# Attention sum: every fourth low half of the rows is made by DVE and not by POOL

### Which function is being tuned?

```python
ex = jnp.exp(alpha - amax[dst])
denom = jax.ops.segment_sum(ex, dst, num_segments=n)
attn = ex / jnp.maximum(denom[dst], 1e-10)
out = jax.ops.segment_sum(h_src * attn[..., None], dst, num_segments=n)
return out.reshape(n, H * D) + bias          # H = 8 heads, D = 32
...
x = _layernorm(x + out)                       # then x @ weight of 20 relations for layer 4
```

### What does the change do?

Low half m (two steps) with m % 4 = 3 is made by DVE, 103 of 415; it is done after the addition of the step s with s % 8 = 2, for m = s / 2 + 2. DVE counts these on a semaphore of their own, and TensorE waits on the one or the other.

```diff
@@ POOL, weigh
                     for m in (2 * c, 2 * c + 1):
-                        if m < HALVES:
+                        if m < HALVES and m % 4 < 3:
                             low(m)
@@ DVE, attention_sum
+                def row_low(m):
+                    dve.wait_ge(s_split_high, m + 1)
+                    dve.tensor_tensor(s_row_low[m % 8], ring[:, m % 8 * 2:m % 8 * 2 + 2, :], s_row_high[m % 4].bitcast(F32),
+                                      ALU.subtract).then_inc(s_split_fourth, 1)
...
                             if s % CH == CH - 1 and c + 2 < CHUNKS:
                                 mark(c + 2)
+                            if s % 8 == 2 and s // 2 + 2 < HALVES:
+                                row_low(s // 2 + 2)
@@ TensorE, sum_products
                         pe.wait_ge(s_split_high, m + 1)
-                        pe.wait_ge(s_split_low, m + 1)
+                        if m % 4 == 3:
+                            pe.wait_ge(s_split_fourth, m // 4 + 1)
+                        else:
+                            pe.wait_ge(s_split_low, m // 4 * 3 + m % 4 + 1)
```

More of the change, by code:

```diff
@@ L361, in build @@
         s_exp, s_weighed, s_marked, s_done, s_added, s_ln = (sem("s_" + n) for n in ("exp", "weighed", "marked", "done", "added", "ln"))
-        s_split_high, s_split_low = (sem("s_split_" + n) for n in ("high", "low"))
+        s_split_high, s_split_low, s_split_fourth = (sem("s_split_" + n) for n in ("high", "low", "fourth"))
         s_w_high, s_w_low, s_xt_high, s_xt_ready, s_bank_full, s_bank_free = (
```

### Where does the old version spend its time?

One profiled execution on the slowest core, in us unless ns is written; L12 is line 12 of the kernel. 1 busy time (PEld: TensorE's weight loads), 2 busy tenths in 40 slices (PEclk: granted clock), 3 DMA queues, 4 the chain that ended last, 5 costly groups with the idle time before them and its releaser, 6 DMA issues.

```text
span 6086.1 us, 86195 instructions
## 1 busy us (share of the span) xinstructions
PE 4746.9 (78%) x22799; PEld 3457.2 (57%) x22800; DVE 3892.0 (64%) x9628; ACT 1764.7 (29%) x3490; POOL 4018.2 (66%) x3827
## 2 busy tenths in 40 slices
PE   8999789999987777776666666268889887766665
PEld 7888658888864444344444444147777775333333
DVE  6667676655657666666666666866666665755655
ACT  4555315555530000002222222145555551000000
POOL 0000277777747777776777777268989985777776
PEclk9999889999988787887888888679999998767766
DMA  5888746666654444446777777167777774344444
GB/s 233 334 337 348 277 139 231 236 231 227 233 172 115 128 127 128 128 127 207 243 243 243 244 244 245 57 198 243 246 245 252 245 242 148 113 119 119 117 119 113
DMA packets 403055, 1216.64 MB, mean 200 GB/s; under 512 B 128834, under 2 KB 205100, under 8 KB 351717
## 3 DMA queue, kind: packets, MB, share of 16 engines
q1 hardware_dynamic: 248101, 783.55, 35.5%
q0 software_dynamic: 154560, 428.42, 24.6%
HBM read 623.34 MB, written 588.32 MB: 199 GB/s over the span
## 4 chain that ended last, share of the span: by engine, by line
PE 54%; DVE 12%; issue 11%; POOL 9%; DMA 8%; DVEq 3%; SPq 2%; ACT 1%; POOLq 0%; ACTq 0%
PE ps L1717 22%; PE ps L1741 9%; PE ps L1903 7%; PE ps L1675 5%; PE ps L1657 5%; POOL A L720 3%; DMA ring<-rows_dram 3%; POOL ring L720 3%; DVEq L1011 3%; DMA work<-place_dram 2%; DVE A L1046 2%; DVE W L1046 2%; POOL ring_r L737 1%; PE ps L1794 1%; SPq L553 1%
## 5 line engine op out<-in xcount | busy, mean ns | idle before, releaser
L708 POOL DMA_INDIRECT ring<-table,idx x2202 | 2099.9, 954 | 694.4 <-issue 379.7
L1717 PE MATMUL ps<-ring,W 128*128 128x256 f32 x2936 | 1025.6, 467 | 286.0 <-DVE W L1046 147.4
L1717 PEld LDWEIGHTS ps<-ring,W 128*128 128x128 f32 x2936 | 604.0, 226 | 617.6 <-DVE W L1046 300.9
L1717 PE MATMUL ps<-ring,A 128*128 128x256 f32 x1468 | 570.5, 492 | 240.3 <-DVE A L1046 197.1
L1059 DVE TENSOR_TENSOR X<-X,ps 128x256 f32 x1660 | 686.6, 414 | 12.4 <-PE ps L1717 9.9
L1903 PE MATMUL ps<-W_r,work_r 128*128 128x512 f32 x1960 | 619.9, 399 | 0.0
L1394 DVE TENSOR_TENSOR X<-X,ps 128x264 f32 x830 | 353.1, 425 | 334.9 <-PE ps L1885 251.6
L1717 PEld LDWEIGHTS ps<-ring,A 128*128 128x128 f32 x1468 | 284.0, 230 | 491.8 <-DVE A L1046 344.1
L1741 PE MATMUL ps<-W_r,work_r 128*128 128x512 f32 x1568 | 562.9, 441 | 0.0
L733 POOL TENSOR_TENSOR ring<-ring,work 128x1024 f32<-128x1024 f32 x208 | 406.1, 1952 | 236.8 <-DMA ring<-rows_dram 236.6
L1046 DVE TENSOR_SCALAR W<-iota,srcf,norm 128x128 f32<-128x128 f32 x830 | 298.2, 360 | 359.4 <-PE ps L1717 355.6
(11 more groups left out here) (316 smaller groups left out, 9106.8 us busy)
## 6 DMA issues: line engine op xcount, KB each, us to landing
ring<-rows_dram SPq DMA_DIRECT2D x208, 528.0 KB, 5.3
table<-A SPq DMA_DIRECT2D x50, 2048.0 KB, 9.5
table<-A SPq DMA_DIRECT2D x98, 1024.0 KB
table<-X SPq DMA_DIRECT2D x48, 2048.0 KB, 10.6
table<-A SPq DMA_DIRECT2D x49, 1280.0 KB, 5.5
table<-W SPq DMA_DIRECT2D x49, 1280.0 KB, 8.1
rows_dram<-ring SPq DMA_DIRECT2D x52, 1056.0 KB, 4.6
rows_dram<-A SPq DMA_DIRECT2D x52, 1056.0 KB, 4.6
```

The costliest lines, as they stand in the source:

```text
L708: pool.indirect_dma_start(out=f_ring[:, m % NR, :], out_offset=None, in_=src, in_offset=bass.IndirectOffsetOnAxis(ap=idx[:, EDGES + m:EDGE ...
L1717: pe.matmul(ps[:, n % banks, 0:D], marks_[:, n % G, :], rows, start=True, stop=True).then_inc(wk.step_done, 1)
```

### How long did it take before?

| | before |
|---|---|
| median of 3 runs | 6080.79 us (6079.87 to 6081.03) |
| profiled execution's own time | 6088.12 us |
| its span in the trace | 6086.1 us |
| attention sum, L733's first to L737's last start | 3978.7 to 5042.7 us |
| TensorE busy over the whole span | 4746.9 us, 78% |
| DVE | 3892.0 us, 64% |
| POOL | 4018.2 us, 66% |
| ACT | 1764.7 us, 29% |

### Did it help?

Change in run time: +0.39%.

| | before | after |
|---|---|---|
| median | 6081.32 us (10 runs) | 6104.89 us (9 runs) |
| ratio of after to before | | 1.0039, 95% interval 1.0029 to 1.0049 |
| profiled execution's own time | 6088.12 us | 6106.53 us |
| its span in the trace | 6086.1 us | 6104.7 us |
| DVE busy, whole span | 3892.0 us | 3988.5 us |

The kernel is slower by 24 us (18 to 30, the interval times 6081). The profiled pair differs by 18.6 us, and nearly all of it arises in the attention sum: from the first to the last of the 830 steps TensorE took 1063.8 us before and 1081.0 us after, 17.2 us more, by the starts of the high halves' matmuls in the two traces.

The account below looks back on a forecast made before the run. TensorE, 89% busy in the attention sum's middle 900 us, nearly sets the pace, leaving some 97 us idle to win. Terms -15 - 3 + 12 + 3 gave about -3 us: 6078 us, range 6052 to 6102.

Parts of the forecast that it names:

- 18 us saved on POOL: Attention sum: 15 us from low halves leaving the chain plus 3 us from DVE's two-operand work.
- 15 us lost on DVE: Attention sum: 12 us in the row's normalising plus a few us, taken as 3, of late additions.
- the chain of waits: Attention sum: POOL's low halves (L737) were put at 6.7% of the stage's chain, 60 us or 45 subtractions.
- 3 us for DVE meeting a busy POOL less often: DVE's two-operand work, such as L1362 (424 to 1,190 ns), would wait less for POOL: 3 us saved.
- the quarter: Of 45 low-half subtractions on the attention sum's chain, a quarter, 11, could leave: 15 us saved.
- What a subtraction takes on DVE: Each of 103 moved subtractions of 528 columns was estimated at 1.4 us, including 0.75 us of waiting; 145 us in all.
- the row's chain of normalising: Subtractions within the last three steps before it, in a third of 49 windows, lose about 0.7 us: 12 us.
- late additions: DVE's additions in the attention sum that come late were to cost a few us, entered as 3.
- SyncE's path: After normalising, SyncE stores the row and only then issues the next loads; a delay there was to show, 12 us.
- The way to the other side that I named: Each subtraction's 1.4 us reaches additions or row's chain in a third of cases: +48 against 15, 6114 us; slower given 0.28.

Follow-up runs that it names:

- POOL's relief alone: Against the kernel before: low halves with m % 4 = 3 not made, TensorE multiplies the high half twice, DVE's load unchanged; 6071.1 us, ratio 0.9974.
- the four other kernels of the experiments: DVE subtraction cut to 8 columns 6084.66 us; DVE subtractions only behind steps 8 to 16 6100.37, only behind 0 to 7 6089.42; those 54 low halves unmade 6082.4.
- two mirrored kernels: Against the kernel before, DVE makes low halves only behind steps 8 to 16 (54), 6100.37 us, or only behind steps 0 to 7 (49), 6089.42 us.

### Why was the prediction wrong?

The forecast was 6078 us, 3 us faster, as the sum of 18 us saved on POOL and 15 us lost on DVE, with 6102 us as the upper end. Measured were 6104.89 us, 24 us slower. The main cause: DVE's 103 added subtractions cost some 40 us, not 15. With them alone, and POOL still making every low half, the kernel was 41 us slower (30 to 51); with POOL's relief alone it was 16 us faster (10 to 21). The two add up to 25 us slower, against 24 measured.

- What POOL's relief is worth. I took a quarter of its low halves on the chain of waits, 11 of 45, for 15 us, and 3 us for DVE meeting a busy POOL less often. The first was near: 16 us measured, and with the relief alone the low halves' share of the chain over the same 900 us fell from 6.7% to 5.0%, 15 us. But the quarter was a guess, and that it came out is in part luck: with only 54 of the 103 taken off POOL, those that fall behind steps 8 to 16 of a window, the kernel was 2 us faster (from 7 faster to 4 slower). The reason for the 3 us was not borne out, since the norm's two DVE instructions averaged 1,194 and 1,082 ns with the relief alone, against 1,093 and 1,073 ns before. Of the 141 us taken off POOL, 95 turned into waits for row loads.
- What a subtraction takes on DVE. The estimate was 1.4 us, 145 us in all; it took 1.247 us, 128 us in all. This was near, and its make-up too: 0.70 us where POOL ran nothing at its start, 1.61 us where it ran something, which is what was left of POOL's instruction (1.06 us on average) and 0.55 us. The Trainium skill, page "SBUF — State Buffer", section "SBUF: two separate sides", says that a DVE instruction with two SBUF inputs and a GpSimd instruction that reads SBUF hold one pair of ports exclusively, each for its whole length. The trace agrees: an 8-column subtraction took 159 ns alone and 922 ns when it met POOL, of which 894 ns were the rest of POOL's instruction.
- What of that reaches the end. This is the step that failed. It read: three PSUM buffers hide most of the 145 us, and what shows is the row's chain of normalising, behind which SyncE issues the next loads, 0.7 us in a third of 49 windows, 12 us, and 3 us of late additions. The measured 40 us of 128 are 31%; with the subtractions alone it was 41 us of 137, 30%. I had let 10% through, 15 us of 145. SyncE's path was the wrong one: a row load was issued 0.74 us on average after the step that frees its place, before and after alike (worked out from both traces, 194 loads). What grew was TensorE's wait for DVE itself: for additions from 30.8 to 44.1 us. The wait for the low part of the turned row, which the window's products need, grew from 20.6 to 34.9 us, but it was 29.8 us with POOL's relief alone, so the smaller part of that growth is the subtractions'. Some of their cost runs through POOL, which they hold up: TensorE waited 51.5 us for its low halves with the relief alone, and 61.0 us in the changed kernel. Nor did the cost sit in a few steps. The 54 subtractions behind steps 8 to 16 cost 18 us, and the 49 behind steps 0 to 7 some 18 us as well (worked out).
- What the forecast left out. Idle time is not all that a delay costs. Of the 17.2 us that the 830 steps took longer, TensorE was idle for 5.4 us and busy for 11.8 us, and an estimated 7 us of the latter come from 14 us more at 1.2 GHz in place of 2.4. With the subtractions alone these stretches rose from 85.6 to 104.8 us; with the relief alone they fell to 71.2 us. They followed waits of TensorE, but that the subtractions brought them about is not shown: these are single executions, and the four other kernels of the experiments had between 68.5 and 85.8 us.
- Averages misled here. DVE was 67% busy and waited 252 us for TensorE, so I read its slack as cover. But its slack is scattered in waits of 0.8 us (252 us in 315), while the new piece is 1.6 us long when it meets POOL, in a fixed place of a queue that DVE works off in the order of its program, and TensorE, 89% busy, has little idle time of its own to take up a delay. That this is why 31% got through is argued from the rows; the 31% itself is measured.
- The way to the other side that I named, a third of the subtractions' time reaching the additions or the row's chain, gave 6114 us, from 48 us of cost and 15 of relief; measured were 40 and 16. It had the mechanism, and I gave it too little weight.

### What carries over to other kernels?

Moving work from an engine that is 90% busy to one that is 67% busy paid here only for the part of the busy engine's time that ended a wait of the pacing engine: 16 us of 141, because POOL mostly ran ahead and then waited for loads. Price the receiving side by how soon the pacing engine needs what stands behind the moved piece in the ordered queue, not by its mean slack: 128 us of new DVE work cost 40. Count the pacing engine's busy time and its granted clock before and after as well as its waits: here the waits held 5.4 of 17.2 us. And test both halves alone, since a relief and a cost can depend on the place in different ways: two mirrored kernels differed by 12 us and pointed to the wrong cause until the relief of one was measured by itself.

### What did the runs show of the hardware?

That a DVE subtraction with both inputs in SBUF stands still behind a running POOL instruction was expected; that its size hardly matters for this was not. The one of 8 columns took 155 ns at its shortest and 589 ns on average, the one of 528 columns 696 ns and 1,247 ns: 434 and 551 ns of standing. Cutting the work by 98% therefore took only half of the time away. POOL pays as well: the low halves that it still made took 1,423 ns on average (443.9 us for 312), against 1,363 ns before (565.8 us for 415). The 34 of them that started while a DVE subtraction ran took 1,781 ns on average, the other 278 took 1,379 ns.

The clock of TensorE fell to 1.2 GHz within the busy middle of the stage too: in the kernel before at 4243.6 us, after a wait of 2.08 us, and a pair of 512-column matmuls then took 1.05 us in place of 0.63.
